# Running the state-space scan beside the expert layer: four phases of a two-layer model merged into one

**Trace summary.** One profiled execution on the slowest core, in us unless ns is written; L12 is line 12 of the kernel. 1 busy time (PEld: TensorE's weight loads), 2 busy tenths in 40 slices (PEclk: granted clock), 3 DMA queues, 4 the chain that ended last, 5 costly groups with the idle time before them and its releaser, 6 DMA issues. The chain is left out here.

```text
span 2003.8 us, 42445 instructions
## 1 busy us (share of the span) xinstructions
PE 1762.9 (88%) x16556; PEld 1343.8 (67%) x16556; DVE 1219.7 (61%) x3016; ACT 878.5 (44%) x1557; POOL 470.5 (23%) x424
## 2 busy tenths in 40 slices
PE   6999999999998985999998476665889999999996
PEld 5888888888886763778776122223467777778785
DVE  0024444444443774654455799996397888889985
ACT  4533333332333433444444654443265555556652
POOL 1223423333334305800000376662000000000000
PEclk9999999999999996999999798888899999999998
DMA  2000000000002106333320000001231121212121
GB/s 86 21 1 24 24 10 13 24 24 12 11 24 76 32 1 201 89 90 95 92 92 27 0 0 1 0 0 34 86 118 55 45 87 44 87 44 88 45 87 44
DMA packets 55510, 97.04 MB, mean 48 GB/s; under 512 B 11424, under 2 KB 38176, under 8 KB 52776
## 3 DMA queue, kind: packets, MB, share of 16 engines
q1 hardware_dynamic: 55260, 94.95, 14.5%
q10 hardware_dynamic: 108, 0.15, 0.0%
HBM read 92.57 MB, written 2.51 MB: 47 GB/s over the span
## 5 line engine op out<-in xcount | busy, mean ns | idle before, releaser
L1431 POOL TENSOR_TENSOR sc_sb_bx<-sc_sb_dtx,sc_sb_bs 128x1024 f32<-128x1024 f32 x64 | 150.5, 2353 | 91.4 <-DVE sc_sb_h L1443 63.6
L1906 ACT ACTIVATE re_sb_z<-re_ps_misc 128x512 bf16<-128x512 f32 x192 | 107.4, 594 | 129.8 <-PE re_ps_misc L1720 86.6
L1443 DVE TENSOR_TENSOR_SCAN sc_sb_h<-sc_ps_a,sc_sb_bx 128x512 f32<-128x512 f32 x128 | 150.3, 1206 | 18.6 <-ACT sc_ps_a L1415 18.6
L1105 DVE TENSOR_TENSOR mo_sb_gated<-mo_sb_hidden,mo_sb_gate 128x512 f32<-128x512 f32 x100 | 74.4, 744 | 139.5 <-ACT mo_sb_hidden L1077 136.0
L544 POOL TENSOR_TENSOR g_sb_squares_sum<-g_sb_squares_sum,at_sb_qT 128x512 f32<-128x512 f32 x64 | 81.7, 1276 | 310.5 <-ACT at_sb_qT L475 310.5
L1077 ACT ACTIVATE mo_sb_hidden<-mo_ps_h,mo_sb_b 128x512 f32<-128x512 f32 x100 | 68.8, 688 | 166.5 <-PE mo_ps_h L1020 166.5
L1358 PE MATMUL sc_ps_y<-sc_sb_hc,all_sb_ident 128*128 128x512 f32 x256 | 126.6, 626 | 0.0
L1807 PE MATMUL re_ps_out<-re_sb_up,re_sb_W 128*128 128x256 f32 x512 | 121.3, 381 | 1.2 <-ACT re_sb_W L1891 1.2
L506 DVE COPY at_sb_state<-at_ps_state_sum 128x128 f32<-128x128 f32 x64 | 18.5, 289 | 169.0 <-PE at_ps_state_sum L420 169.0
L1807 PEld LDWEIGHTS re_ps_out<-re_sb_up,re_sb_W 128*128 128x128 f32 x512 | 96.2, 191 | 19.9 <-issue 5.4
L515 DVE SCALAR_TENSOR_TENSOR g_sb_gated<-at_ps_out,at_sb_nw,g_sb_gated 128x512 f32 x64 | 48.1, 751 | 94.3 <-ACT at_sb_qT L475 94.3
(11 more groups left out here) (259 smaller groups left out, 4844.4 us busy)
## 6 DMA issues: line engine op xcount, KB each, us to landing
re_sb_b_all<-re_b SPq DMA_DIRECT2D x16, 2048.0 KB, 8.0
mo_sb_gate<-mo_gates SPq DMA_DIRECT2D x36, 256.0 KB, 3.1
mo_sb_w<-in_w_dram SPq DMA_DIRECT2D x10, 640.0 KB, 9.8
at_sb_w<-in_qkv_w_dram SPq DMA_DIRECT2D x18, 256.0 KB, 3.0
mo_sb_gate<-mo_gates SPq DMA_DIRECT2D x20, 192.0 KB, 2.8
mo_sb_gate<-mo_gates SPq DMA_DIRECT2D x16, 224.0 KB, 2.8
at_sb_tbl<-in_decay_dram SPq DMA_DIRECT2D x18, 193.5 KB, 2.3
mo_sb_gate<-mo_gates SPq DMA_DIRECT2D x20, 160.0 KB, 2.7
```

Of the source, the lines that this page charges most:

```text
L1105: nc.vector.tensor_tensor(gated[n % 2][:, :], hidden[n % 2][:, :], gate[n % NG][:, :], ALU.mult).then_inc(gated_ready, 1)
L1431: nc.gpsimd.tensor_tensor(bx[g % BXS][:, :, :], dtx[:, :, tokens(g)], bs[g % BSS][:, :].unsqueeze(1).broadcast_to([P, KD, BLK]), ALU.mult) ...
L1443: nc.vector.tensor_tensor_scan(h[g % 2][:, d, :], a[g % 2][d][:, :], bx[g % BXS][:, d, :], 0.0, ALU.mult, ALU.add).then_inc(scanned, 1)
L1906: nc.scalar.activation(z[:, n, :, 4 * j:4 * j + 4, :], misc[j % 2][:, :].rearrange("p (r a t) -> p a r t", r=4, a=2), ACT.Copy).then_inc(S ...
```

**Timings so far.**

| | us |
|---|---|
| three runs: lowest, median, highest | 2005.05, 2007.9, 2008.91 |
| span of the profiled execution (no other time of it is listed) | 2003.8 |
| busy in that span: PE, DVE, ACT, POOL | 1762.9, 1219.7, 878.5, 470.5 |
| stretch from the start of the experts to the end of the second norm | 780.7 to 1394.9 |

**Task.**

```python
x = layernorm(x + linear_attention(x))          # x: 4 sequences x 512 tokens x 256
x = layernorm(x + moe(x))                       # 16 routed + 2 shared experts, 176 hidden rows each
x = layernorm(x + scan(x))
x = layernorm(x + retrieval(x))

def moe(u):                                     # returns u + experts, so the residual counts twice
    out = u + shared(u)
    for w1, b1, w2, b2, g in experts:           # g: gate of a token, 0 unless among the top 4
        out += (relu(u @ w1 + b1) @ w2 + b2) * g[:, None]

def scan(x):                                    # per sequence; 16 states n
    dt_r, B, C = split(x @ W_xproj.T + b_xproj, [128, 144])
    dt = softplus(dt_r @ W_dt.T + b_dt)
    h[t, d, n] = exp(dt[t, d] * A[d, n]) * h[t-1, d, n] + dt[t, d] * B[t, n] * x[t, d]
    y[t, d] = sum_n h[t, d, n] * C[t, n]
```

**Modification.** Experts, their norm, step sizes and scan become one phase, `blend_phase`. Its program is written as *slots*: job k is in slot k, and a lane is put into a slot by a table. The lanes of sequence i begin in slot 25(i+1)+12, and 16 lanes are spread over 25 slots (two slots with a lane, then mostly one without); those of the last sequence take a slot each. So slots 0 to 36 have no lane, slots 37 to 99 hold 41 lanes beside 63 jobs, slots 100 to 110 hold 7 lanes without jobs, and slots 112 to 127 the last 16. In slots 25(i+1)+1 to 25(i+1)+11 stands the *chain* of sequence i: copy the experts' result, turn, add, normalize, turn back, project, step sizes. After a sequence's last lane its result is turned, added, normalized and turned back over the following slots.

- Experts work in place in three PSUM banks. The rest for `gatedL` comes from a 13th matmul with minus the identity (`rest`), and ACT copies it.
- B and C go to DRAM (an ACT DMA) and come back by two DMAs a lane that spread a row over 128 partitions; the spreading matmuls, the bf16 parts and ACT's copies of B are gone.
- The factors `a` have one PSUM bank for each half; the scan and the weighing work out of it.
- For three sequences POOL adds up y (`add_y`); the last is still summed by PE.
- One PSUM bank (`spare`) serves all steps of all chains, one after the other.
- A table of ACT that holds both Exp and Ln is loaded once, and again after each root.

```diff
+def lane_slot(l):
+    i, n = divmod(l, STATES)
+    return FTILES * (i + 1) + OFF + (n * FTILES // STATES if i < NBLK - 1 else n)
...
+            def _(pe):
...
+                for k in range(BLEND_SLOTS):
+                    if k + 1 < JOBS:
+                        rows(k + 1)
+                    if 1 <= k <= JOBS:
+                        rest(k - 1)
+                    if 2 <= k < JOBS + 2:
+                        sums(k - 2)
+                    i, o = chain_at(k)
+                    if o == 2:
+                        pe.wait_ge(kept, (i + 1) * KD)
+                        turn(i, 0, branch, "branch")
...
+                    if o == 7:
...
+                        low_rank(i, "rank", slice(0, DT_RANK), DT_RANK)
...
+            def _(pool):
...
+                def spread_dt(i):
+                    pool.wait_ge(dt_ready, i + 1)
...
+                def inflow(l):
+                    pool.wait_ge(dtx_ready, l // STATES + 1)
+                    pool.wait_ge(b_loaded[l % NS], (l // NS + 1) * 16)
+                    if l >= 2:
+                        pool.wait_ge(scanned, (l - 1) * KD)
...
+                for l in range(LANES):
+                    i, n = divmod(l, STATES)
+                    if n == 0:
+                        if l:
+                            add_y(l - 1)
+                        spread_dt(i)
+                    inflow(l)
+                    if n >= 2 and i < NBLK - 1:
+                        add_y(l - 1)
...
+            def _(act):
...
+                for k in range(BLEND_SLOTS):
+                    lane = LANE_AT.get(k)
+                    if k < JOBS:
+                        relu(k)
+                    if lane is not None:
+                        factors(lane, 0)
+                    if 1 <= k <= JOBS:
+                        high(k - 1)
+                    if lane is not None:
+                        factors(lane, 1)
+                    if 1 <= k <= JOBS:
+                        low(k - 1)
...
+                    if o == 10:
+                        sizes(i, 1)
+                        powers(i)
...
+            def _(dve):
...
+                for k in range(BLEND_SLOTS):
+                    lane = LANE_AT.get(k)
+                    if k < JOBS:
+                        gated(k)
+                    if lane is not None:
+                        scan(lane, 0)
+                        scan(lane, 1)
+                        weigh(lane, 0)
+                        weigh(lane, 1)
...
+                    if o == 11:
+                        times(i)
...
-        with scope(nc, "st") as st:
-            step_tables(M, st)
-            experts_phase(nc, M, D)
-            layernorm_phase(nc, M)
-            scan_phase(nc, M, D)
-        layernorm_phase(nc, M)
+        blend_phase(nc, M, D)
```

More of the change, by code:

```diff
@@ new lines, in cut_x, with relu @@
+                def cut_x(i):
+                    if i >= 2:
+                        act.wait_ge(h_product, (i - 1) * FTILES)
+                    nc.scalar.activation(xH[i % 2][:, :, :], M.xT[:, :, block_of(i)], ACT.Copy).then_inc(x_high, 1)
+                def relu(n):
+                    act.wait_ge(h_product, n + 1)
+                    nc.scalar.activation(ps_h[n % NP][:, :], ps_h[n % NP][:, :], ACT.Relu,
+                                         bias=b1[:, n % FTILES:n % FTILES + 1]).then_inc(relu_ready, 1)
```

792 lines of the change are left out of this document (391 added, 401 removed).

**Outcome.** Faster: a run takes 2.7% less time than it did.

The changed kernel takes **1951.0 us** (median of five runs, 1949.1 to 1966.9) against 2007.9 before: a ratio of 0.9727, 95% interval [0.9708, 0.9746]. Predicted were 1922, in a range of 1868 to 1968: the direction is right, and of the 86 us of gain 57 came.

A forecast was written before the change was run, and what follows sets the result against it. GpSimd was to set the pace beside experts, 4.70 us a lane, TensorE and VectorE close behind. Starts, chains, handovers and lanes summed to 1309 against 1394.9: gain 86, span 1918, plus 4.1 gives 1922 us, range 1868 to 1968.

The forecast's parts named there:

- Slots 0 to 24, the start: Expert slots before any chain, 3.03 us of TensorE each: end at 866, bounds 863 and 870.
- The pace of a lane, 4.70: Lanes beside experts: GpSimd sets 4.70 us a lane; three slots need GpSimd 9.4, TensorE 9.1, VectorE 8.7.
- The nine lanes, 41 and 46: Each sequence's first nine lanes beside jobs: 41 us in sequence 0, 46 in sequences 1 and 2 with y and a cut.
- The stall of the earlier trace rows should strike only the next block's cut of x.: VectorE slowed beside GpSimd, 3.44 us for 1.29 earlier: expected only at that cut, 2 us a sequence taken.
- The chain slots, 49: Eleven slots with chain and seven lanes: 33.3 + 7.4 + 5 + 1.6 + 2 = 49 us, where GpSimd needs 33.
- The handover, 14: Serial path from TensorE's last projection through step sizes and GpSimd to the next sequence's lanes: 14 us, TensorE losing some 11.
- Each root takes two table loads, 2 us of which show.: Norm roots on ScalarE: two table loads of 1.28 us each, 2 us showing in a chain.
- B and C hidden: Reads of B and C, 3.1 us to landing, issued two slots ahead: hidden; if late, at most 3.1 a lane.
- The last 16 lanes and the end, 78: After the last handover: lanes 16 x 3.69 = 59 us, sequence 2's y 6, the end 12.5: to 1309.
- VectorE alone: Faster rival: queues give way and VectorE alone bounds from 927 on, 307 us of work; 1869 us, chance 0.17.
- TensorE's low level: Rival with less gain: a fifth of TensorE's work beside the experts at 1.2 GHz costs 41 us; 1963, chance 0.12.
- The chained slot: Slower rival: dependent steps through single buffers make a lane slot 5.7 us, costing 103 us; 2025, chance 0.08.

The follow-up runs named there:

- the rounding first: In ScalarE's queue the last job's rounding moved ahead of the lane's first factor, against the changed kernel: 1946.9 us.
- the norm in halves: On the kernel with later copies: B and C read two slots earlier, root without table loads, normalizing on ScalarE in two halves a slot apart: 1917.2 us.
- later copies: On the kernel with the rounding first: ScalarE's spare-bank copies one slot later, Exp and Ln in two slots, lanes one slot later: 1926.7 us.

**Why the prediction was right, and where not.**

The forecast was 1922 and the range held, but the mechanism was right only in part. Here are the parts of the prediction's sum between the first scan of sequence 0 and that of sequence 3. The measured ones come from the changed kernel's trace, cut where the prediction cuts: a chain ends with TensorE's last projection, and the handover starts there.

| us | predicted | measured | more |
|---|---|---|---|
| nine lanes of sequence 0, to slot 50 | 41 | 47.6 | 6.6 |
| chain 1 | 49 | 54.2 | 5.2 |
| handover | 14 | 14.2 | 0.2 |
| nine lanes of sequence 1, to slot 75 | 46 | 55.2 | 9.2 |
| chain 2 | 49 | 53.5 | 4.5 |
| handover | 14 | 14.2 | 0.2 |
| nine lanes of sequence 2, to slot 100 | 46 | 49.1 | 3.1 |
| seven lanes without jobs, chain 3 and handover | 45 | 55.5 | 10.5 |

- **Slots 0 to 24, the start.** Slots of 3.03 as worked out, but for the first three. The first scan came at 924.3, predicted 927: slot 25 begins 4 sooner (861.9 for 866), and chain 0 takes 48.2 for 47.
- **The pace of a lane, 4.70.** Right in size (9.57 / 2 = 4.79), wrong in its owner. The sum had GpSimd's 9.4, TensorE's 9.1 and VectorE's 8.7 for three slots; the two runs without the add show that GpSimd did not set it, and the time line shows TensorE with 9.09 of 9.57 filled. That the size came out is luck in part: three needs lay within 8% of each other.
- **The nine lanes, 41 and 46.** This failed most beside jobs: the sum let the steady pace hold from the first scan on. In the trace it holds only some slots later. In sequence 0 TensorE waits 4.66 for a rounding, and the matmuls behind that start 0.37 to 0.43 apart up to 932.3. ScalarE then waits 2.84 for TensorE ahead of its rounded copy of a later block's x, and VectorE's cut, which needs the copy, stands ahead of the next job:

```profile
935.25 2.56 DVE L1431 TENSOR_TENSOR all_sb_xT_part<-all_sb_xT,mo_sb_xH 128x1024 fp32r<-128x1024 f32 x1 [2.75 <-ACT mo_sb_xH L1287]
```

The sum gave this cut 1.2 and 2 of stall in sequence 1, and no wait; in sequence 0 it had none. With the rounding first the nine lanes of sequence 0 take 43.3. In sequences 1 and 2 y's norm makes one slot 9.6.
- **"The stall of the earlier trace rows should strike only the next block's cut of x."** This step failed as well. It looked at the step sizes and passed over the norm, whose four instructions read and write SBUF beside GpSimd: 5.48 for 1.38, in five of the eight norms. The 2 us taken for it were within its bounds, but the norm stood outside of them. The Trainium skill (SBUF — State Buffer, Who interferes with whom) says that a VectorE instruction in a two-port mode contends with GpSimd, as does one with two inputs in SBUF with a GpSimd instruction that reads SBUF; that the later of the two is blocked for the whole of the other; and that `tensor_scalar` can enter such a mode. The trace agrees on the block, 2.49 and 2.43 for 0.40; which mode the instruction was in, it doesn't show. Beside jobs a stall of 4.1 cost about 2.5, since the slots behind it caught up: without the add slot 5 gave 4.1, and chain 1 gave 2.6. Beside the seven lanes without jobs three stalls stand in VectorE's order: the norm 5.44 for 1.38, the variance's small instruction 1.89 for 0.17, and one of the step sizes 3.24 for 1.23. They make 7.8 us, and without the add this stretch fell from 55.5 to 48.8.
- **The chain slots, 49.** The mechanism (relu and rounding are queued behind the copy) is right, and without lanes so is the size: chain 0 has 7.5 us of stalls (48.2 less 33.3 and 7.4), where 6 were given. Beside lanes they come to 13.5 (54.2 less the same) for 8.6, and of these 4.1 are the length of the norm's stall.
- **The handover, 14.** Right in mechanism and size, 14.2 each time, from the end of TensorE's last projection to the first scan:

```profile
909.10 1.02 PE L1179 MATMUL mo_ps_spare<-mo_sb_log,mo_sb_wdt 128*128 128x512 f32 x2
...
924.35 2.35 DVE L1444 TENSOR_TENSOR_SCAN mo_ps_a<-mo_ps_a,mo_sb_bx 128x512 f32<-128x512 f32 x2 [4.41 <-POOL mo_sb_bx L1257]
```

TensorE waits 3.21, 1.07 and 4.66 for a rounding, 9 where some 11 were given. From slot 11 alone it takes 10.2; the 52.3 and 58.2 of the chains' slots above hold the rest.
- **"Each root takes two table loads, 2 us of which show."** True of chain 0 (2.2), not beside lanes.
- **B and C hidden:** right. Two inflows waited 1.8 each, and the earlier reads left the time as it was (1953.1 for 1952.0; the phase ended 1.1 sooner).
- **The last 16 lanes and the end, 78:** right to 0.1 us.
- **Rivals.** VectorE alone did not bound it. TensorE's low level had a part: the granted clock from 919 to 1216 is 0.93, so 0.07 / 0.5 = 14% of 297 us at 1.2 GHz, which costs at most 21 us (half of it), and less where TensorE waits in that time. The kernel with the norm in halves bounds it further: it has 0.96 from 862 to 1180, where this one has 0.94 from 862 to 1212. That is some 17 us less at the low level, worth at most 8 of the 37 us by which its phase ends sooner. The chained slot's sign, TensorE waiting for the rounding, came in the chains and behind the handover (0.36 to 1.90 in slots of chain 0), not its 5.7 us a lane in the steady slots. How the 39.6 divide between queue, stall and clock was not measured by itself.

**What to carry to other kernels.**

When phases are laid beside each other, price not only the instructions but the places in each in-order queue: one copy of 0.7 us ahead of a relu and a rounding made TensorE wait in slot after slot of a chain, and moving copies, Ln and lanes one slot later gave back 20 us with no work removed. A pace that holds in the steady state must not be laid over a restart: behind a serial handover the engines need some slots to get back to it. A run that takes the suspected engine's work away (here the add) shows whether that engine sets the pace; an engine whose need equals the pace need not. A stall that is followed by slots with slack costs less than its length, so measure what it costs before building around it.

**What the runs showed of the hardware that was not expected.**

- VectorE's normalizing (`tensor_scalar`, one input and both scalars per partition, all in SBUF) is held up until GpSimd's instruction ends, although alone it shows no doubled pace: 1.38 / 4 = 0.345 for 256 columns, where the weighing takes 0.59 for 512. Beside GpSimd `bn_stats` is not held up (407 to 430 ns, alone as well), nor is the reciprocal where the two meet (160 to 180 ns; once in this kernel, four times with later copies).
- A short instruction is held up as a long one: one of 4 elements took 1664 ns in the mean in place of 160.
- Code behind the phase that no edit touched took 603.0 to 610.7 us, at granted clocks of 0.97 to 0.95. A few us in the phase cannot be told by the total alone; the stretches of the trace can tell them.
- A wait that the profile puts down to a DMA need not be one: 41.1 us of GpSimd's waits, named after the reads of B, ended with VectorE's weighing.
